# Layer 1's experts in split fp32r products, with the gate logits and the W1 product ahead of them

**Trace summary.** One profiled execution on the slowest core, in us unless ns is written; L12 is line 12 of the kernel. 1 busy time (PEld: TensorE's weight loads), 2 busy tenths in 40 slices (PEclk: granted clock), 3 DMA queues, 4 the chain that ended last, 5 costly groups with the idle time before them and its releaser, 6 DMA issues.

```text
span 425.0 us, 7249 instructions; the slowest of 8 cores (424.2 to 425.0 us)
## 1 busy us (share of the span) xinstructions
PE 375.3 (88%) x2851; PEld 268.3 (63%) x2851; DVE 274.5 (65%) x578; ACT 204.4 (48%) x439; POOL 108.4 (26%) x122
## 2 busy tenths in 40 slices
PE   2799999978899999988999899989899988899993
PEld 1468877645666657975326679968454556467882
DVE  5599997767677744994998599895013248523413
ACT  2576431276766641616951594446878804423300
POOL 3380010046876674020002000434300004001000
PEclk9999999999999999999999999999999999999999
DMA  7680026000000000010002000000600069200000
GB/s 188 209 268 4 0 61 187 1 2 2 2 2 9 2 0 2 2 30 2 0 3 74 0 1 2 20 6 1 145 2 2 2 186 305 80 0 2 0 2 25
DMA packets 17963, 19.43 MB, mean 46 GB/s; under 512 B 6402, under 2 KB 15277, under 8 KB 17930
## 3 DMA queue, kind: packets, MB, share of 16 engines
q1 hardware_dynamic: 16042, 16.34, 13.5%
q10 hardware_dynamic: 1888, 2.63, 2.3%
HBM read 18.71 MB, written 0.26 MB: 45 GB/s over the span
## 4 chain that ended last, share of the span: by engine, by line
PE 39%; DVE 27%; issue 13%; ACT 11%; POOL 6%; DMA 2%; SPq 0%; POOLq 0%; DVEq 0%; ACTq 0%
PE PS L417 22%; PE PS L926 4%; DVE R L1911 4%; ACT R L1579 3%; POOL R L1266 3%; PE PS L636 3%; DVE R L1925 3%; ACT R L1451 3%; DVE st L1644 3%; DMA R<-in_xT_dram 2%; DVE nm L1813 2%; PE PS L620 2%; PE PS L596 2%; POOL XT L1283 1%; DVE XT L1694 1%
## 5 line engine op out<-in xcount | busy, mean ns | idle before, releaser
L1221 POOL TENSOR_TENSOR rstd<-ve,nhalf 128x2 f32<-128x2 f32 (+1 forms) x20 | 15.7, 783 | 177.5 <-DVE ve L1651 169.0
L1451 ACT ACTIVATE R<-PS,nm 128x256 f32<-128x256 f32 x80 | 36.8, 474 | 27.1 <-DVE nm L1813 25.7
L1266 POOL TENSOR_TENSOR R<-R,rs 128x1024 f32<-128x1024 f32 x20 | 37.6, 1892 | 33.5 <-DVE rs L1820 33.5
L417 PE MATMUL PS<-R 128*128 128x256 f32 (+1 forms) x168 | 40.2, 393 | 2.1 <-ACT R L1466 0.7
L417 PEld LDWEIGHTS PS<-R 128*128 128x128 f32 x168 | 31.3, 190 | 9.6 <-issue 1.8
L1813 DVE TENSOR_REDUCE nm<-PS 128x4 f32<-128x1024 f32 x20 | 24.4, 1225 | 16.5 <-PE PS L596 9.2
L1579 ACT ACTIVATE R<-PS 128x1024 f32<-128x1024 f32 x32 | 31.0, 1022 | 8.3 <-PE PS L926 8.3
L1830 DVE COPY R<-PS 128x512 f32<-128x512 f32 x40 | 27.3, 687 | 10.2 <-PE PS L620 10.1
L636 PE MATMUL PS<-R 128*64 128x128 f32 x320 | 26.3, 285 | 3.2 <-DVE R L1830 3.1
L620 PE MATMUL PS<-ident,R 128*128 128x128 f32 x160 | 25.8, 285 | 3.6 <-POOL R L1266 3.6
L427 PE MATMUL PS<-zeros 128*128 128x512 bf16 x111 | 27.2, 380 | 0.0
(11 more groups left out here) (275 smaller groups left out, 817.6 us busy)
## 6 DMA issues: line engine op xcount, KB each, us to landing
R<-in_K_rwkv_dram SPq DMA_DIRECT2D x2, 1024.0 KB, 11.6
R<-in_V_rwkv_dram SPq DMA_DIRECT2D x2, 1024.0 KB, 18.2
R<-in_wqkv_l_dram SPq DMA_DIRECT2D x3, 512.0 KB, 11.9
R<-in_fside_dram SPq DMA_DIRECT2D x2, 616.0 KB, 8.6
X<-in_x_dram SPq DMA_DIRECT2D x4, 256.0 KB, 4.4
R<-in_xT_dram SPq DMA_DIRECT2D x1, 1024.0 KB, 10.2
R<-in_w_fcT_dram SPq DMA_DIRECT2D x1, 1024.0 KB, 7.6
R<-in_w_projT_dram SPq DMA_DIRECT2D x1, 1024.0 KB, 10.7
```

The lines of the kernel that those rows point to most:

```text
L417: ins = mm(dst, lhsT, rhs, start=(first and i == 0), stop=(last and i == len(pairs) - 1))
L1266: pool.tensor_tensor(E[:, i % 2, h:h + 4], E[:, i % 2, h:h + 4], rs[:, i % 2, h:h + 4].unsqueeze(2).to_broadcast([P, 4, KEYS]), ALU.mult). ...
L1451: ins = act.activation(E[:, i % 2, x], s[:, e, j], ACT.Exp, bias=nm[:, i % 2, x:x + 1], accum_out=sm[:, i % 2, x:x + 1])
```

**Starting point.**

| | before |
|---|---|
| time, median of 3 (lowest to highest) | 427.34 us (426.77 to 427.57) |
| profiled execution: time / span | 426.75 us / 425.0 us |
| granted TensorE clock, cores | 0.997 to 0.999 |
| PE busy | 375.3 us (88%) |
| DVE busy | 274.5 us (65%) |
| ACT busy | 204.4 us (48%) |
| POOL busy | 108.4 us (26%) |
| K_rwkv load, 2 x 1024 KB | 11.6 us from issue to landing |
| V_rwkv load, 2 x 1024 KB | 18.2 us from issue to landing |

**Computes.**

```python
x = x + att_out
h = _ln(x, ln2_w, ln2_b)
conf_r = jax.nn.sigmoid(jnp.einsum('btc,ec->bte', h, conf_rwkv))
conf_t = jax.nn.sigmoid(h @ conf_trans)[..., None]
confidences = jnp.concatenate([conf_r, conf_t], axis=-1)
difficulty = jax.nn.sigmoid(h @ w_diff)[..., None]
affinity = h @ W_aff
bids = confidences * capital_shares * difficulty + affinity
winners = jnp.argmax(bids, axis=-1)
...
hr = jnp.square(jax.nn.relu(jnp.einsum('nc,ech->enh', flat_h, K_rwkv)))
out_rwkv = jnp.einsum('enh,ehc->enc', hr, V_rwkv)
out_trans = flat_h @ W1 * jax.nn.sigmoid(flat_state @ W2) @ W3
all_out = jnp.concatenate([out_rwkv, out_trans[None]], axis=0)
onehot = jax.nn.one_hot(flat_w, E, dtype=flat_h.dtype)
final = jnp.einsum('ne,enc->nc', onehot, all_out) * scale
return x + final.reshape(B, T, C)
```

**Patch.**

- The expert weights K and V, the transposed tokens and the squared activations are each split into a high part (rounded to fp32r) and a low part (value minus high part, fp32r). Each f32 product becomes three fp32r products: high x high, high x low, low x high.
- ScalarE makes the high parts, VectorE the low parts. K is split around the normalisation ahead of Wr (ScalarE ahead of that evacuation of the tokens, VectorE behind the normalisation), V after the sigmoid of Wr (ScalarE) and behind the second normalisation (VectorE), the tokens right ahead of the up-projection.
- ScalarE now computes ReLU and then the square's high part; VectorE computes the full square and subtracts the high part.
- The gate logits and the W1 product are issued ahead of the up-projections, where they were between up and down.
- The one semaphore of the loads becomes two; the high part of K lies in XT, the high part of V in a region of its own, and the low parts overwrite the loaded weights.

```diff
--- before.py
+++ after.py
@@ -167,6 +167,12 @@
         zW = overlay("zW", 20736, [2, DC, LRK])
         zS = overlay("zS", 16384, [N])
         SQ = overlay("SQ", 0, [NH, 2, HT, NC])
+        krwL = overlay("krwL", 20480, [2, DC, HID])
+        vrwH = overlay("vrwH", 11888, [2, HT, D])
+        vrwL = overlay("vrwL", 24576, [2, HT, D])
+        heH = overlay("heH", 0, [2, HT, NO])
+        heL = overlay("heL", 4096, [2, HT, NO])
+        xoS = overlay("xoS", 28672, [2, DC, NO])
         wkv1P = overlay("wkv1P", 24576, [2, DC, 2 * D])
         R = sb("R", [34816])
 
@@ -258,8 +264,10 @@
         G = r(9216, DC, NO)
         ST = r(10240, DC, NO)
         TT = r(11264, DC, NO)
-        SS2 = r(12288, DC, NO)
-        He = r(0, 2, HT, NO)
+        SS2 = r(33792, DC, NO)
+        hx = r(30720, 4, NC)
+        sqx = r(32768, 2, NC)
+        krwH = XT[:].rearrange("p i c n -> p (i c n)")[:, 0:2 * DC * HID].rearrange("p (x c n) -> p x c n", x=2, c=DC)
 
         PS = ctx.enter_context(nc.psum_tensor("PS", [P, 8, 512], F32))
         bk = [PS[:, i, :] for i in range(8)]
@@ -291,7 +299,10 @@
         ld_wqkv1 = sem("ld_wqkv1")
         ld_wout = sem("ld_wout")
         ld_w7 = sem("ld_w7")
-        ld_exp = sem("ld_exp")
+        ld_krw, ld_vrw = sem("ld_krw"), sem("ld_vrw")
+        krw_high, krw_split = sem("krw_high"), sem("krw_split")
+        vrw_high, vrw_split = sem("vrw_high"), sem("vrw_split")
+        xos_high, xos_split = sem("xos_high"), sem("xos_split")
         st_out = sem("st_out")
         xt_ready = sem("xt_ready")
         xth_ready = sem("xth_ready")
@@ -1087,35 +1098,38 @@
             mark("ss2", A)
             turn_own(XN, ready=4 * U + 4, spins=2)
             turned_own = g.job(A)
-
-            pe.wait_ge(ld_exp, 64)
+            if g.claim(V):
+                pe.wait_ge(V.free, g.space(V))
+            s = g.bank(V)
+            spin(4, s)
+            pe.wait_ge(A.free, turned_own)
+            for t in range(TO):
+                ins = accumulate(s[:, 8 * t:8 * t + 7], [(xo(c, t), gatew[:, c, 0:7]) for c in range(DC)])
+            ins.then_inc(V.full, 1)
+            wide(V, W1, own)
+
+            pe.wait_ge(krw_split, 1)
+            pe.wait_ge(xos_split, 1)
             for x in range(2):
                 for i in range(HT // 2):
                     if g.claim(A):
                         pe.wait_ge(A.free, g.space(A))
                     s = g.bank(A)
-                    if (x, i) == (0, 0):
-                        spin(4, s)
-                        pe.wait_ge(A.free, turned_own)
                     for j in range(2):
                         m = 2 * i + j
-                        ins = accumulate(s[:, NO * j:NO * j + NO], [(Krw[:, x, c, P * m:P * m + P], own(c)) for c in range(DC)])
+                        ins = accumulate(s[:, NO * j:NO * j + NO], project(
+                            lambda w, c: (krwH, krwL)[w][:, x, c, P * m:P * m + P], lambda w, c: xoS[:, w, c]))
                     ins.then_inc(A.full, 1)
                     mark("expert_relu", A)
-            if g.claim(V):
-                pe.wait_ge(V.free, g.space(V))
-            s = g.bank(V)
-            for t in range(TO):
-                ins = accumulate(s[:, 8 * t:8 * t + 7], [(xo(c, t), gatew[:, c, 0:7]) for c in range(DC)])
-            ins.then_inc(V.full, 1)
-            wide(V, W1, own)
+            pe.wait_ge(vrw_split, 1)
             for x in range(2):
                 pe.wait_ge(sq_ready, NH * HT + HT // 2 * (x + 1))
                 if g.claim(V):
                     pe.wait_ge(V.free, g.space(V))
                 s = g.bank(V)
                 for j in range(TO):
-                    ins = accumulate(s[:, D * j:D * j + D], [(He[:, x, k, P * j:P * j + P], Vrw[:, x, k]) for k in range(HT)])
+                    ins = accumulate(s[:, D * j:D * j + D], [pair for k in range(HT) for pair in split3(
+                        lambda w: (heH, heL)[w][:, x, k, P * j:P * j + P], lambda w: (vrwH, vrwL)[w][:, x, k])])
                 ins.then_inc(V.full, 1)
             mark("expert", V)
             pe.wait_ge(tt_ready, 1)
@@ -1181,10 +1195,10 @@
             for w in EXPERT:
                 sp.dma_start(w7[:, EXPERT.index(w)], a[w].rearrange("(c p) n -> p c n", p=P)).then_inc(ld_w7, 16)
             for x in range(2):
-                sp.dma_start(Krw[:, x], a["K_rwkv"][x].rearrange("(c p) n -> p c n", p=P)).then_inc(ld_exp, 16)
+                sp.dma_start(Krw[:, x], a["K_rwkv"][x].rearrange("(c p) n -> p c n", p=P)).then_inc(ld_krw, 16)
             sp.wait_ge(PJ.full, 1)
             for x in range(2):
-                sp.dma_start(Vrw[:, x], a["V_rwkv"][x].rearrange("(c p) n -> p c n", p=P)).then_inc(ld_exp, 16)
+                sp.dma_start(Vrw[:, x], a["V_rwkv"][x].rearrange("(c p) n -> p c n", p=P)).then_inc(ld_vrw, 16)
 
             sp.wait_ge(xn_ready, 4 * U + 5)
             sp.dma_start(out.rearrange("(t p) d -> p t d", p=P), XO[:]).then_inc(st_out, 16)
@@ -1600,15 +1614,29 @@
                     act.wait_ge(A.full, g.take(A))
                     act.activation(RT[:, k - 2], g.bank(A)[:, 0:2 * P].rearrange("p (m q) -> p m q", m=DC), ACT.Copy).then_inc(A.free, 1)
             act.activation(warmed[:, 2:3], ones[:, 0:1], ACT.Sigmoid)
+            act.wait_ge(ld_krw, 32)
+            for x in range(2):
+                act.activation(krwH[:, x], Krw[:, x], ACT.Copy).then_inc(krw_high, 1)
             evac_own(18, 20)
             for dst, fn in ((SG, ACT.Sigmoid), (ST, ACT.Copy), (SS2, ACT.Sigmoid)):
                 act.wait_ge(A.full, g.take(A))
                 act.activation(dst, g.bank(A).rearrange("p (m n) -> p m n", m=DC), fn).then_inc(A.free, 1)
+                if dst is SG:
+                    act.wait_ge(ld_vrw, 32)
+                    for x in range(2):
+                        act.activation(vrwH[:, x], Vrw[:, x], ACT.Copy).then_inc(vrw_high, 1)
             evac_own(22, 24)
+            act.wait_ge(A.free, g.total(A))
+            act.activation(xoS[:, 0], XOT[:], ACT.Copy).then_inc(xos_high, 1)
             for x in range(2):
                 for i in range(HT // 2):
                     act.wait_ge(A.full, g.take(A))
-                    act.activation(He[:, x, 2 * i:2 * i + 2], g.bank(A).rearrange("p (m n) -> p m n", m=2), ACT.Relu).then_inc(A.free, 1)
+                    k = HT // 2 * x + i
+                    if k >= 4:
+                        act.wait_ge(sq_ready, NH * HT + k - 3)
+                    act.activation(hx[:, k % 4], g.bank(A), ACT.Relu).then_inc(A.free, 1)
+                    act.wait_ge(A.free, g.total(A))
+                    act.activation(heH[:, x, 2 * i:2 * i + 2].rearrange("p m n -> p (m n)"), hx[:, k % 4], ACT.Square).then_inc(sqh_ready, 1)
             act.wait_ge(lg_ready, 1)
             act.activation(lg[:, :, 0:4], lg[:, :, 0:4], ACT.Sigmoid).then_inc(conf_ready, 1)
 
@@ -2023,6 +2051,10 @@
             cross_out(1)
             stats(0, V, XO, again=True)
             normalise_both()
+            for x in range(2):
+                dve.wait_ge(krw_high, x + 1)
+                ins = tt(krwL[:, x], Krw[:, x], krwH[:, x].bitcast(F32), ALU.subtract)
+            ins.then_inc(krw_split, 1)
             dve.wait_ge(xn_ready, 4 * U + 3)
 
             dve.wait_ge(A.free, g.total(A, marks["sg"][0]))
@@ -2030,6 +2062,12 @@
             tt(G, g.bank(V).rearrange("p (m n) -> p m n", m=DC), SG, ALU.mult).then_inc(V.free, 1)
             stats(0, V, XO, XP)
             normalise(0, XN, XP)
+            for x in range(2):
+                dve.wait_ge(vrw_high, x + 1)
+                ins = tt(vrwL[:, x], Vrw[:, x], vrwH[:, x].bitcast(F32), ALU.subtract)
+            ins.then_inc(vrw_split, 1)
+            dve.wait_ge(xos_high, 1)
+            tt(xoS[:, 1], XOT[:], xoS[:, 0].bitcast(F32), ALU.subtract).then_inc(xos_split, 1)
 
             def shares():
 
@@ -2064,8 +2102,11 @@
             for x in range(2):
                 for i in range(HT // 2):
                     dve.wait_ge(A.free, g.total(A, marks["expert_relu"][HT // 2 * x + i]))
-                    he = He[:, x, 2 * i:2 * i + 2]
-                    tt(he, he, he, ALU.mult).then_inc(sq_ready, 1)
+                    k = HT // 2 * x + i
+                    done(tt(sqx[:, k % 2], hx[:, k % 4], hx[:, k % 4], ALU.mult))
+                    dve.wait_ge(sqh_ready, NH * HT + k + 1)
+                    tt(heL[:, x, 2 * i:2 * i + 2].rearrange("p m n -> p (m n)"), sqx[:, k % 2],
+                       heH[:, x, 2 * i:2 * i + 2].rearrange("p m n -> p (m n)").bitcast(F32), ALU.subtract).then_inc(sq_ready, 1)
             shares()
             dve.wait_ge(V.full, g.take(V))
             dve.wait_ge(A.free, g.total(A, marks["ss2"][0]))
```

**After the run.** Faster: a run takes 0.78% less time than it did.

| | before | after |
|---|---|---|
| time, median | 427.05 us | 423.75 us |
| range | 426.51 to 427.57 | 423.29 to 424.08 |
| ratio, 95% interval | | 0.9922 [0.9905, 0.9939] |
| profiled execution: span of the slowest core | 425.0 us | 422.0 us |
| spans of the eight cores, mean | 424.5 us | 421.2 us |

The kernel is 3.3 us faster (0.0078 x 427.05; by the interval 2.6 to 4.1 us).

The account below looks back on a forecast made before the run. TensorE was taken to set the pace of the last stage. Cheaper products save 5.2 us, a stall costs 0.9, so 4.3 us less: 423.0 us predicted, range 421.9 to 424.7.

Parts of the forecast that it names:

- The main cause: Last stage, up- and down-projections: 64 f32 products become 192 fp32r products, 27.8 us become 22.6, 5.2 us less.
- The order: Last stage: logits and W1 occupy TensorE from 386.06 to 388.7 us while VectorE makes low parts of V and tokens.
- The stall: Ahead of the up-projections: tokens' low part comes at 389.6 us, logits and W1 end at 388.7, TensorE stalls 0.9 us.
- The splits of K and the squares: K's two subtractions (4.6 us) fit VectorE's 5.03 us idle; second expert's squares are wanted only after a 5.6 us down-projection.
- The step that VectorE would fall slightly behind TensorE: Up-projections: two VectorE passes of 0.69 us per group of 1.41 us of matmuls, VectorE falling slightly behind.
- the end: Behind the last matmul: only the last additions, the statistics and the store follow; no change in time was forecast.
- The sum: Whole kernel: 5.2 us from cheaper products less 0.9 us of stall gives 4.3 us less.
- The strongest rival: Subtractions beside ScalarE's copies cost about twice, delaying Wo by 4.2 us, tokens' low part 4.6 more: 432 us; slower 0.04.

**Why the prediction was right, and what it left out.**

**The main cause.** The last stage, from the first product after the last turn of the tokens to the end of the last matmul, was a single uninterrupted run of TensorE, and the change makes its products cheaper. An f32 product of 256 columns takes 0.43 us there (two matmul records), three fp32r products 0.35 us. With 64 products replaced by 192, the up-projections fell from 13.92 to 11.38 us and the down-projections from 13.81 to 11.31 us: 5.04 us. The prediction said 5.2, a little too much. With the split in the up-projections alone the stage took 29.74 us, in the down-projections alone 29.74 us, against 32.24 before and 27.87 with both. So the cause is shown, and the halves add up once the 0.66 us wait of the whole change is counted. The Trainium skill, page "FP8 and Floating Point Precision", section "TensorE Precision Notes", says that true FP32 makes four passes through the array. The trace agrees roughly: one f32 product costs 0.433 / 0.118 = 3.7 fp32r products, more than the three that replace it.

**The order.** The prediction gave the moved logits and W1 product no gain of their own, only a cover for the splits. With the order alone changed and all products f32, the kernel stayed at a ratio of 1.0002 [0.9992, 1.0012]. With the split products but the old order TensorE waited 3.58 us for the low part of the tokens. On one core the granted clock then had a mean of 0.59 for 4 us, and the up-projections took 12.9 us (12.9 to 14.1 over all cores) and not 11.4. That kernel took 428.25 us (427.72 to 428.44) against 427.31 (426.76 to 427.85) before the change, 0.9 us slower. With VectorE's work in the order of the change, the whole gain hangs on the 2.6 us of other work put ahead. Whether the old order would do as well with the low part of the tokens made before the second subtraction of V was not run.

**The stall.** The prediction had VectorE finish the low part of the tokens (behind two subtractions of V) 0.9 us after the W1 product ends. The up-projections started 0.66 us after it. Most of the difference is that VectorE was ready for the next pass 4.40 us after it began the subtractions (385.04 to 389.44), where 4.6 was estimated. With the tokens' part moved between the two subtractions the stage fell by 0.64 us to 27.23, so the order of VectorE's work was the reason.

**The splits of K and the squares.** As predicted, the subtractions of K fitted in VectorE's idle time; 0.63 us of it was left. The step that VectorE would fall slightly behind TensorE in the up-projections was wrong. The prediction's own numbers, two passes of 0.69 us against 1.41 us of matmuls for each group, already spoke against it, and the pairs of passes start 1.41 us apart (392.54 to 402.43 for seven steps), just the pace of the groups.

**What failed: the end.** The prediction took everything behind the last matmul as unchanged. The additions and the normalisation were (3.74 us before and after), but the end of the span came 0.60 us later behind them. An 8 KB packet of VectorE's instructions was fetched during the store in all eight cores, and the store's own packets ran for 1.50 to 1.73 us and not for 0.89 to 0.99. With eighteen small fills added on VectorE, the packet came about 13 us earlier, ahead of the store, and the end took 2.67 us and not 3.32. So it depends on where the packet falls in VectorE's program, which the change lengthened from 578 to 591 instructions. The Trainium skill, page "Runtime: NRT & Kernel Launch", section "Instruction fetch mechanics", tells that a sequencer fetches its program by a DMA queue of its own in 16 KiB blocks. The trace agrees on the queue, and for VectorE it shows packets of 8 KB.

**The sum.** Predicted was 4.3 us less, from 5.2 us for the products less 0.9 us for the stall. The stage gave 4.37 us, from 5.04 less 0.66. Both terms were about 0.2 us too large and nearly cancelled, so that the total of the stage was met this closely is partly luck. The store took 0.60 us back, which leaves 3.77 us. Measured were 3.3 us [2.6, 4.1], and 423.75 us against the 423.0 forecast, inside the range.

In the profiled executions the rest can be placed. The mean span of the eight cores fell by 3.38 us (424.54 to 421.16): the stage 4.32 us less (28.29 us on one core), the end 0.60 us more, and 0.34 us more at the start, where the first gather product of layer 0 began at a mean of 60.09 us before and 60.43 after. Whether the change moved that start is not shown: in single cores of the other kernels it began anywhere from 58.5 to 61.6 us, and nothing was changed in the work ahead of it. From there to the last turn of the tokens every kernel takes 324.3 to 324.5 us where the clock is undisturbed, so the split of K costs nothing there.

**The strongest rival** was that subtractions beside ScalarE's copies take twice as long (432 us). They did not, as far as they met: the two subtractions of K took 4.49 us with a copy of V beside the last 0.7 us of them, and the two of V 4.48 us with the 0.63 us copy of the tokens beside them. In the up-projections, where ScalarE is busy for most of the time, VectorE's passes over 512 elements took the same 0.69 us as before the change.

**What to carry to other kernels.**

Where TensorE alone sets a stage and computes in f32, read from the trace what one product costs in each form. At 256 columns three fp32r products with high and low parts took 0.35 us against 0.43, and it pays if the other engines are idle enough to make the parts. Put work that needs no split ahead of the first split product: a wait of 3.58 us for a low part cost its own length and 1.5 to 2.7 us more at the lower clock behind it, while one of 0.66 us cost only itself. Make the operand that the next product waits for ahead of weights that are wanted 11 us later; that took 0.64 us off the stage.

**What was not expected of the hardware.**

- An 8 KB packet of VectorE's instructions during the final store of 256 KB moved the end by 0.6 us (3.32 against 2.67 us behind the last pass); eighteen fills of VectorE were enough to move it out of the way.
- An idle time of 3.58 us of TensorE was followed by a granted clock with a mean of 0.59 over 4 us on one core, and on two others by 0.50 over the same stretch; with a wait of 0.66 us it stayed at 1.00.
- On one core of the changed kernel, and on two with the fills, the up-projections took 0.43 us longer than on the others, at a granted clock of 1.00. No run explains it.
